# Extra TensorE products with unread results in a four-layer kernel on one core

### Which function is being tuned?

```python
x = x + L0_attn(layernorm(x))   # selective-scan mixer, x is 4 x 256 tokens of 512
x = x + L0_ffn(layernorm(x))    # selected neurons
x = x + L1_attn(layernorm(x))   # 32 heads, low-rank queries and keys
x = x + L1_ffn(layernorm(x))    # dense layer masked by clusters

def L0_attn(h):
    proj = h @ in_proj_w.T                   # 8192 gate, 8192 + 2048 conv, 128 dt
    hBC = silu(causal_conv1d(hBC, conv_w) + conv_b)
    y = state-space scan in 2 chunks of 128 over 128 heads of 64, + D * x
    y = y * rsqrt(mean(y * y) + EPS) * norm_w * silu(gate)
    return y @ out_proj_w.T

def L0_ffn(x):
    inter = x @ c1_w.T @ c2_w.T              # 512 -> 16 -> 1792
    idx = argmax over each block of 32       # 56 of 1792 neurons per token
    h = relu(w1[idx] . x)
    return h @ w2t[idx]

def L1_attn(x):
    q = (x @ Wq_c.T + bq_c) @ Wq_up.T + bq_up
    kv = x @ Wkv_c.T + bkv_c
    attn = softmax(q @ k.T / sqrt(192))
    return sum over the heads of (attn @ v) @ Wo.T + bo

def L1_ffn(x):
    dots = softmax(x @ centroids.T / 0.1)
    hits = dots > 0.01
    return where(query_sel & row_sel, x @ weight.T + bias, 0)
```

### What does the change do?

A new helper `busy(n, bank)` issues `n` TensorE products of 128 by 128 bfloat16, read from the constant of ones and written to the last 128 columns of a PSUM bank. Nothing reads what they write. They are placed at 18 places of TensorE's program, and at seven of these a wait for another engine is put ahead of them.

```diff
--- before.py
+++ after.py
@@ -550,6 +550,12 @@
         @block.tensor
         def _(pe):
             mm = nc.tensor.matmul
+            filler = ones.bitcast(BF16)
+
+            def busy(n, bank):
+
+                for _ in range(n):
+                    mm(PS[:, bank, 3 * P:], filler[:, 0:P], filler[:, 0:P], start=True, stop=True)
 
             def narrow(bank, at, ones_of, v, h):
 
@@ -601,11 +607,17 @@
                 else:
                     first(1)
                     mean_wide(n, 0, sd)
+                busy(16, S)
                 mean_wide(n, 1, sd)
+                pe.wait_ge(s["ln_xc"], 2 * n + 1)
+                busy(30, B)
                 for h in range(2):
                     spread(n, h)
+                    busy(12, C + h)
                 for h in range(2):
                     spread_wide(n, h, sd)
+                pe.wait_ge(s["ln_xn"], 2 * n + 1)
+                busy(60, B)
 
             def project(bank, w, h):
                 for k in range(KD):
@@ -626,6 +638,7 @@
 
             pe.wait_ge(s["cst_in"], 16)
             pe.wait_ge(s["dt_set"], 1)
+            busy(24, A)
             layernorm(0, ([("x_in0", 16)], [("x_in1", 16)]), sd=sd)
 
 
@@ -767,6 +780,7 @@
             groups(group)
             pe.wait_ge(s["ssq"], NT)
             for h in range(2):
+                busy(8 + 14 * h, LB + 1)
                 pe.wait_ge(s["sqd"], NT + 1 + h)
                 for k, v in enumerate((sumsq, ysq)):
                     for c in range(4):
@@ -777,6 +791,9 @@
 
             def last_part(n):
                 h, m = divmod(n, KD)
+                if n == 0:
+                    pe.wait_ge(s["oacc"], 2 * (NT - 2))
+                    busy(14, XB)
                 if m == 0:
                     pe.wait_ge(s["z_last"], h + 1)
                 if n < KD:
@@ -815,19 +832,29 @@
             pe.wait_ge(s["ol_x"], KD + 1)
             mean(1, 0)
             last_part(7)
+            pe.wait_ge(s["ol_x"], 2 * KD - 1)
+            busy(12, B)
             pe.wait_ge(s["ol_x"], 2 * KD)
             mean_wide(1, 0)
+            pe.wait_ge(s["ol_m"], 2 * KD)
+            busy(20, S)
             pe.wait_ge(s["x1"], 2 * KD)
             mean(1, 1)
+            busy(10, S)
             mean_wide(1, 1)
+            pe.wait_ge(s["ln_xc"], 3)
+            busy(24, B)
             spread(1, 0)
+            busy(32, B)
             spread_wide(1, 0)
             spread(1, 1)
+            busy(20, S)
             pe.wait_ge(s["f_in"], 16 * 4)
             pe.wait_ge(s["ln_xn"], 3)
             c1_part(0, A, range(2))
             spread_wide(1, 1)
             c1_part(0, A, range(2, KD))
+            busy(32, B)
             in_part(0)
             in_part(1)
             pe.wait_ge(s["ln_xn"], 4)
@@ -1063,9 +1090,12 @@
                     latent_kv(1, S)
                 if w == 2:
                     keys_turned()
+                if NV <= w < NV + 4:
+                    busy(20, A)
                 if 4 <= w < NV + 4:
                     values(w // 2 - 2, i, v)
                 if w == NV + 2:
+                    busy(24, A)
                     project_out(0)
                 if v in (0, 4) and w >= NV:
                     sum_up(i - 1, v // 4)
@@ -1113,10 +1143,13 @@
             mean(3, 0)
             mean_wide(3, 0)
             project_out(1)
+            pe.wait_ge(s["ln_xc"], 7)
+            busy(14, B)
             spread(3, 0)
             pe.wait_ge(s["x3"], 2 * KD)
             mean(3, 1)
             spread_wide(3, 0)
+            busy(24, S)
             mean_wide(3, 1)
             pe.wait_ge(s["d_in"], 16 * 5)
             pe.wait_ge(s["ln_xn"], 7)
```

### Where does the old version spend its time?

The page is one execution under the profiler, slowest core; times in us unless marked ns, Lnnn a source line. Parts: engine busy times, 40 slices in busy tenths (PEclk is TensorE's granted clock), DMA queues, the critical chain, the costliest instruction groups (busy, mean ns, idle before and its releaser), DMA issues. The chain is left out here.

```text
span 2136.6 us, 34069 instructions
## 1 busy us (share of the span) xinstructions
PE 2058.8 (96%) x13018; PEld 1671.3 (78%) x13018; DVE 1597.0 (75%) x1762; ACT 1455.9 (68%) x3148; POOL 783.3 (37%) x428
## 2 busy tenths in 40 slices
PE   6899999999999999999999999997799989999988
PEld 5788888888888888888888888884587758888865
DVE  6778788878877877887887888787623347878775
ACT  4777776777777777677777777772633357877872
POOL 2244444544354445434444434534344200101011
PEclk9999999999999999999999999997999989999999
DMA  2222221222222213222222212222142110101001
GB/s 105 109 89 78 91 109 69 80 99 79 89 90 96 83 69 119 70 99 80 70 99 90 98 70 99 79 81 50 37 129 88 51 44 21 31 21 31 12 3 40
DMA packets 56242, 157.46 MB, mean 74 GB/s; under 512 B 16657, under 2 KB 27153, under 8 KB 47633
## 3 DMA queue, kind: packets, MB, share of 16 engines
q1 hardware_dynamic: 56080, 155.28, 21.0%
HBM read 152.64 MB, written 2.62 MB: 73 GB/s over the span
## 5 line engine op out<-in xcount | busy, mean ns | idle before, releaser
L618 PE MATMUL PS<-xnh,wh 128*128 128x512 f32 x1272 | 510.4, 401 | 8.6 <-DVE xnl L1623 5.8
L620 PE MATMUL PS<-xnh,wl 128*128 128x512 f32 x1272 | 497.6, 391 | 0.0
L619 PE MATMUL PS<-xnl,wh 128*128 128x512 f32 x1272 | 496.7, 391 | 0.0
L1660 DVE SCALAR_TENSOR_TENSOR arena<-PS,arena 128x1020 f32<-128x1020 f32 (+2 forms) x240 | 305.6, 1274 | 31.0 <-ACT arena L1237 25.4
L1198 ACT ACTIVATE PS<-x,arena 128x128 f32<-128x128 f32 x1024 | 308.0, 355 | 21.2 <-DVE arena L1692 20.2
L618 PEld LDWEIGHTS PS<-xnh,wh 128*128 128x128 f32 x1272 | 239.8, 189 | 63.8 <-issue 14.6
L451 POOL TENSOR_TENSOR zl<-arena,zh 128x1024 fp32r<-128x1024 f32 x63 | 176.9, 2808 | 293.3 <-ACT zh L1220 293.3
L620 PEld LDWEIGHTS PS<-xnh,wl 128*128 128x128 f32 x1272 | 239.4, 188 | 52.0
L619 PEld LDWEIGHTS PS<-xnl,wh 128*128 128x128 f32 x1272 | 240.0, 189 | 46.0
L447 POOL TENSOR_TENSOR arena<-arena 128x1024 f32<-128x1024 f32 x63 | 152.7, 2423 | 297.5 <-ACT arena L1216 297.5
L436 POOL TENSOR_TENSOR wl<-arena,wh 128x1024 fp32r<-128x1024 f32 x72 | 174.6, 2425 | 199.3 <-ACT wh L1187 199.3
(11 more groups left out here) (264 smaller groups left out, 4188.3 us busy)
## 6 DMA issues: line engine op xcount, KB each, us to landing
x<-decay SPq DMA_DIRECT2D x64, 1024.0 KB, 4.7
arena<-in_w_xg SPq DMA_DIRECT2D x72, 512.0 KB, 5.6
arena<-in_w_o SPq DMA_DIRECT2D x32, 512.0 KB, 3.4
arena<-in_w_f SPq DMA_DIRECT2D x28, 512.0 KB, 3.5
x<-in_x SPq DMA_DIRECT2D x3, 1024.0 KB, 6.5
arena<-in_w_h SPq DMA_DIRECT2D x16, 192.0 KB, 2.9
arena<-in_w_h SPq DMA_DIRECT2D x16, 129.0 KB, 2.8
out<-x SPq DMA_DIRECT2D x8, 256.0 KB, 2.0
```

The source lines that it names most:

```text
L618: mm(PS[:, bank], ah, bh, start=(n == 0), stop=False)
L619: mm(PS[:, bank], ah, bl, start=False, stop=False)
L620: last = mm(PS[:, bank], al, bh, start=False, stop=(n == len(terms) - 1))
L1660: ins = stt(o, pair_of(bank).rearrange("p q (b t) -> p q b t", t=SEQ)[:, :, :, :SEQ - k], w[:, 3 - k:4 - k], o, ALU.mult, ALU.add)
```

### How fast was the old version?

| | |
|---|---|
| median time of 3 runs | 2136.86 us (2136.84 to 2136.95) |
| profiled execution, its own time | 2138.41 us |
| span of the profile | 2136.6 us |
| TensorE matmul busy | 2058.8 us (96%), 13018 instructions |
| VectorE busy | 1597.0 us (75%) |
| ScalarE busy | 1455.9 us (68%) |
| GpSimd busy | 783.3 us (37%) |
| mean granted TensorE clock | 0.987 |

### Faster or slower?

Change in run time: -0.59%.

The changed kernel took 2125.26 us (median of 4 executions, 2123.98 to 2125.86); the kernel before took 2136.9 us beside it (4 executions, 2136.84 to 2141.49). The ratio is 0.9941, 95% interval 0.9926 to 0.9955: 11.6 us less. The profiled execution has a span of 2124.1 us, 12.5 us under the one of before, at a mean granted clock of 0.995 instead of 0.987.

The account below looks back on a forecast made before the run. No engine is full; a chain of waits through TensorE, ScalarE, VectorE and GpSimd bounds the kernel where the change acts. The terms -5 - 1.5 - 1.2 - 1.2 - 1 + 0.5 = -9.4 us give 2127.5 us, between 2121.5 and 2132.5.

Parts of the forecast that it names:

- The main cause: Where TensorE's products lie on the chain of waits, part run at 1.2 instead of 2.4 GHz; extra products raise the clock.
- The way to a slower kernel: Extra products don't raise the clock; some twenty groups overrun gaps by 0.3 us on average: 2143 us; slower by over 0.2%: 0.04.
- Second norm, -5 us: Second layernorm and first projection: low clock from about 1467 to 1487 us costs some 6 us, counted as 5 us.
- Mixer's end, -1.5 us: Mixer's last products: the low clock from 1449 to 1453 us costs them 1.5 us.
- Last layer, -1.2 us: Last layer's logits take 3.47 instead of 1.95 us, worth 1.2 us if the extra products hold the clock.
- Attention's end, -1.2 us: Attention's end at 2072 us: the low clock costs another 1.2 us.
- First norm, -1 us: At the start, filling the 5.8 us wait ahead of slow products should save 1 us of VectorE's chain.
- Overruns, +0.5 us: Extra products overrunning their gaps by some tenths at a few places take back about 0.5 us.

### Why was the prediction right, and which terms were off?

The forecast was 2127.5 us (2121.5 to 2132.5) and a faster kernel; measured were 2125.26 us and a ratio of 0.9941.

**The main cause** was as forecast: TensorE's products lie on the chain of waits, the extra products hold its clock at 2.4 GHz where it used to fall to 1.2 GHz, and the same products then take about half the time. In the second norm the granted clock went from 0.50 to 1.00, and four products of the first projection from 3.75 to 1.98 us. With the new waits kept and every extra product taken out, the clock was 0.50 again, the four products took 3.75 us, and the ratio to the kernel before was 0.9994 (0.9985 to 1.0004), a gain of 3.2 us at most. With only the seven groups of extra products in the second norm the kernel gained 6.2 us, with all the others 7.1 us. The way to a slower kernel that the forecast named, extra products that do not raise the clock and only overrun, did not come about; only in the first norm did the clock still fall among them (0.77 and 0.81 from 24 to 32 us).

The Trainium skill, page "TensorE: Matmul & The Clock Gate", section "What's actually happening", says "the default state is throttled, and activity releases the throttle". The traces agree: the second norm reads 0.50 without the extra products and 1.00 with them.

The terms below are judged by stretches of VectorE's timeline in eight traces: the kernel before, the changed one twice, and five kernels that keep only part of the products. Every average is of traces with the products of that place against traces without.

**Second norm, -5 us: right.** From the norm's first subtraction to selection's first maximum the three traces with its products took 18.0 us, the four that have products neither there nor at the mixer's end 23.0 us: 4.9 us less. What held the gain at 5 us, where the loss had been counted as some 6, was only in part what the forecast named. The load of c1 did stay where it was (it landed at 1476.6 instead of 1476.3 us), and the first projection now waits for it, but only 0.2 us longer than for VectorE's result. The second matrix, which GpSimd makes, held nothing up: it was ready at 1480.2 us, and the product that reads it started at 1482.6. And one group of products counted as on the chain was not on it. After its second subtraction VectorE goes through nine small operations of its own before the first inverse deviation. It started that one 3.6 us after the subtraction in both traces, although the deviations were ready 0.3 us before in the kernel before and 0.8 us before in the changed one.

**Mixer's end, -1.5 us: right on average.** From the mixer's last output to the norm's first subtraction the three traces with these products took 20.9 us, the five without 21.3 to 24.3, on average 22.3: 1.4 us less. The two places are not independent, though: with the mixer's end products and none in the second norm, the norm's stretch took 20.5 us instead of 23.0, as the low clock lasted a shorter time there.

**Last layer, -1.2 us: mis-sized.** From attention's `value_sum` to the end the four traces with these products took 57.0 us each. The four without took 58.5, 60.1, 61.3 and 61.3 us. I had read the loss from one trace, 3.47 instead of 1.95 us for the logits, and that was the mildest of the four. In the kernel with the waits alone the output projection (5.19 instead of 3.70 us) and the last layer's first product group (4.63 instead of 3.70 us) ran partly slow as well. The average difference is 3.3 us.

**Attention's end, -1.2 us: right on average.** From attention's last maximum to `value_sum` the four traces with these products took 8.9 us each. The four without took 8.8, 10.0, 10.4 and 10.8 us: 1.1 us less on average, and nothing in the one execution in which the clock happened to stay up. With the products of attention's end and of the last norm alone the kernel gained 4.1 us (ratio 0.9981, 0.9972 to 0.9990), where the two terms had been 2.4 us and the traces give 4.4.

**First norm, -1 us: right.** The group of 60 extra products ran partly at the low clock, took 5.15 us, and delayed the first real products. The trace of before and the one of after show only 0.17 us by the end of the mixer, but in the second the norm waited 0.4 us longer for its input. Counted from the norm's first subtraction to the mixer's last output, the four traces with its products took 1429.3 to 1431.0 us and the four without 1431.3 to 1432.3: 1.3 us less on average. What the products gain ahead of that subtraction comes on top in some executions: in the second trace of the whole change the mean just before it took 1.08 instead of 1.94 us. The timing with the first norm's products alone gave 2.1 us (0.2 to 4.3).

**Overruns, +0.5 us: not measured by themselves.** In the trace of after the clear overrun is that group of 60. Where the clock stays at full, the stretches with added products keep to their length: 57.0 us from `value_sum` to the end in all four traces. The forecast took 0.08 us for one extra product. In attention's end, at the full clock, 20 of them took 1.28 us, 0.064 each; at the very start 24 took 2.72 us, 0.113 each. The Trainium skill, same page, section "What you observe", gives 56 and 107 ns from one start to the next. The measured values, which hold a group's last product to its end, are slightly above both.

**The sum, and what was left out.** The five differences above add up to 12.0 us, where the forecast had 9.9 less 0.5 for overruns; the 2.1 us between 12.0 and 9.9 are the last layer's. The forecast added up losses from one trace as if they were fixed, and they are not: the second timing of the whole change, beside other executions of the kernel before, gave 0.9927 (0.9914 to 0.9939), 15.6 us. The 12.5 us between the two traces shown above hold a part that no term names. Attention up to its last maximum, ahead of any added product, took 354.8 us before and 351.4 after, 3.4 us less, nearly all of it in the first 45 us. A kernel with no extra product took 351.5 us there, so the change is not needed for it. Over the eight traces this stretch ranged from 351.4 to 355.1 us, with both traces of the whole change at the short end. Whether that is chance, or whether the earlier products have a part in it, stays open.

### What carries over to other kernels?

Where TensorE takes turns with slower engines on the chain of waits, compare the length of a group with that of the same group elsewhere, and look at the granted clock of the stretch. Products that nothing reads, placed behind the wait that opens a gap and shorter than the gap at the low clock, bought that time back here; the waits without products bought nothing that could be measured. Size such a loss from several traces, since one trace shows only one draw of where the clock falls: the last layer's stretch took between 58.5 and 61.3 us without the products, and 57.0 us in every trace with them. Compare stretches between fixed operations, so that a late input or another stage does not blur the difference.

### What did the hardware show that I had not expected?

- Identical instructions met the low clock at different times and for different lengths. The kernel before ranged from 2136.3 to 2143.5 us over the executions beside the experiments, though its first three had agreed within 0.11 us. Its attention took 365.16 us, and the same code 360.30 us in the kernel with the waits alone.
- At the very start the page grants a clock of 1.00 while products run at half rate: 0.63 us each until 33.5 us in the kernel before, 0.39 us after. In the kernel with the waits alone the same stretch reads 0.50 from 16 to 32 us. The 24 extra products at 4 us in the changed kernel took 0.113 us each under a row that reads 1.00, those of attention's end 0.064. At the start of a kernel the lengths of products told the clock better than the row did.
- A full set of products held the clock, but inside selection, where TensorE was 1.6 to 4 us busy in every 4, it still fell for moments in the kernel after (0.73 and 0.84 at 1492 to 1500 us). The step there is paced by VectorE, and the two traces differ by 0.25 us from selection to attention.
